# Cutting the contraction of the mask products in a latent attention from 128 rows to 96 and 32

## What was changed

The constant tile `rows` goes from 128 partitions to 96, `neg_k` from 128 to 96, and `neg_g` from 128 to 32. The latents' mask product (L1106) then contracts 96 rows and the tokens' product (L1111) 32 rows. What is left out of the sums was multiplied by zero. The host's layout makes the smaller arrays, and their loads move fewer bytes. The counts of instructions and the waits are as before.

```diff
@@ l1_attn, turned(u)
                         else:
                             products(nc, part, cols(G_AT + (4 * m + c) * P), (S.x_hi[:, token(u - B)], S.x_lo[:, token(u - B)]),
                                      last=False)
-                            last = nc.tensor.matmul(part, neg_g[:, 4 * m + c, :], rows[:, u % 2, :], start=False, stop=True)
+                            last = nc.tensor.matmul(part, neg_g[:, 4 * m + c, :], rows[0:PARTS, u % 2, :], start=False, stop=True)
                     last.then_inc(t_up, 1)
@@ build
-             ... ("la_rows", [P, 2, P], BF16),
-             ("la_negk", [P, 8, P], BF16), ("la_negg", [P, 8, P], BF16), ...
+             ... ("la_rows", [96, 2, P], BF16),
+             ("la_negk", [96, 8, P], BF16), ("la_negg", [32, 8, P], BF16), ...
@@ layout
     at = np.arange(P)
-    rows = np.zeros((P, 2, P), f)
-    rows[32:96] = np.where(at[None, :] % 64 >= np.arange(64)[:, None], 0.0, -1e30)[:, None, :]
+    rows = np.zeros((96, 2, P), f)
+    rows[32:] = np.where(at[None, :] % 64 >= np.arange(64)[:, None], 0.0, -1e30)[:, None, :]
     L["la_rows"] = rows.astype(bf16)
-    k = np.zeros((P, 8, P), f)
+    k = np.zeros((96, 8, P), f)
     k[:32] = np.arange(32)[:, None, None] // 2 == np.arange(8)[None, :, None] * 2 + at[None, None, :] // 64
-    L["la_negg"] = k.astype(bf16)
-    k[32:96] = (np.arange(64)[:, None] == at[None, :] % 64)[:, None, :]
+    k[32:] = (np.arange(64)[:, None] == at[None, :] % 64)[:, None, :]
     L["la_negk"] = k.astype(bf16)
+    L["la_negg"] = k[:32].astype(bf16)
```

More of the change, by code:

```diff
@@ L2384, in build @@
              ("la_hi", [P, 2560], F16), ("la_lo", [P, 2560], F16), ("la_w", [P, 2560], F32), ("la_rope", [P, 2, P], F32),
-             ("la_mask", [P, 512], BF16), ("la_own", [P, 16], F32), ("la_ath", [P, 8, 8, 18], F16), ("la_atl", [P, 8, 8, 18], F16), ("la_rows", [P, 2, P], BF16),
-             ("la_negk", [P, 8, P], BF16), ("la_negg", [P, 8, P], BF16), ("lg_hi", [P, 772], F16), ("lg_lo", [P, 772], F16),
+             ("la_mask", [P, 512], BF16), ("la_own", [P, 16], F32), ("la_ath", [P, 8, 8, 18], F16), ("la_atl", [P, 8, 8, 18], F16), ("la_rows", [96, 2, P], BF16),
+             ("la_negk", [96, 8, P], BF16), ("la_negg", [32, 8, P], BF16), ("lg_hi", [P, 772], F16), ("lg_lo", [P, 772], F16),
              ("lg_w", [P, 772], F32), ("lg_bgk", [P, 4], F32), ("lg_wo", [P, 2, P], F32), ("lg_norm", [P, 1], F32),
```

## What the kernel has to compute

```python
B, T, C = x.shape                       # 8, 256, 128
H, L, cs = (N_HEAD, N_LATENTS, CHUNK)   # 16, 64, 128
D = C // H
scale = 1.0 / math.sqrt(D)
k = (x @ W_k.T).reshape(B, T, H, D)
v = (x @ W_v.T).reshape(B, T, H, D)
cos, sin = _rope_cos_sin(T, D, ROPE_THETA)
k = _apply_rope(k, cos, sin)
gates = jax.nn.softmax((x @ W_g.T).reshape(B, T, H, L) * scale, axis=-1)
q = jnp.transpose(latent_queries, (0, 2, 1, 3))
nc = T // cs
kc = jnp.transpose(k, (0, 2, 1, 3)).reshape(B, H, nc, cs, D)
vc = jnp.transpose(v, (0, 2, 1, 3)).reshape(B, H, nc, cs, D)
scores = jnp.einsum('zhld,bhncd->bhnlc', q, kc) * scale
causal = jnp.arange(cs)[None, :] <= jnp.arange(L)[:, None]
scores = jnp.where(causal[None, None, None], scores, -jnp.inf)
probs = jax.nn.softmax(scores, axis=-1)
attn = jnp.einsum('bhnlc,bhncd->bhld', probs, vc)
weighted = jnp.einsum('bhld,bthl->bthd', attn, gates)
out = weighted.reshape(B, T, C) @ W_p.T
```

## Baseline

| what | value |
| --- | --- |
| median of 3 runs (lowest to highest) | 1941.38 us (1941.01 to 1944.79) |
| profiled execution: its time, span of the trace | 1944.79 us, 1943.0 us |
| PE, PEld, DVE, ACT, POOL busy over the span | 1717.3, 1073.9, 1521.2, 1261.3, 445.9 us |
| PE, DVE, ACT busy from 475 to 490 us (a stretch of token units) | 14.86, 12.74, 10.06 of 15 us |
| granted TensorE clock in that stretch | 1.00 |
| starts of the first product of `turned` of two token units in a row | 503.50 and 506.89 us |
| products L1111, first and last start | 128, from 458.5 to 512.0 us |
| product with `neg_g` and its weight load, mean | 219 and 98 ns |

### Its profile

One profiled execution on the slowest core, in us unless ns is written; L12 is line 12 of the kernel. 1 busy time (PEld: TensorE's weight loads), 2 busy tenths in 40 slices (PEclk: granted clock), 3 DMA queues, 4 the chain that ended last, 5 costly groups with the idle time before them and its releaser, 6 DMA issues. The chain is left out here.

```text
span 1943.0 us, 46435 instructions
## 1 busy us (share of the span) xinstructions
PE 1717.3 (88%) x16709; PEld 1073.9 (55%) x16714; DVE 1521.2 (78%) x3697; ACT 1261.3 (65%) x3334; POOL 445.9 (23%) x576
## 2 busy tenths in 40 slices
PE   5999977969779999957769999999968999999786
PEld 4999973437634444435544444444436665666454
DVE  4444457968779999878779999999977877788575
ACT  5666646856646655565458888888856666666675
POOL 1000000318411211110012212212123434335333
PEclk9999988969879999969869999999988999999898
DMA  3200005400034444100046666666620000000000
GB/s 81 91 4 4 4 13 212 168 1 2 2 118 159 154 164 169 73 0 1 0 143 244 221 232 228 222 235 223 229 82 23 1 22 23 22 1 1 1 11 15
DMA packets 52317, 174.88 MB, mean 90 GB/s; under 512 B 7232, under 2 KB 32832, under 8 KB 34752
## 3 DMA queue, kind: packets, MB, share of 16 engines
q1 hardware_dynamic: 51008, 170.81, 24.4%
q10 hardware_dynamic: 1152, 1.90, 0.3%
HBM read 168.17 MB, written 2.95 MB: 88 GB/s over the span
## 5 line engine op out<-in xcount | busy, mean ns | idle before, releaser
L864 DVE TENSOR_TENSOR ps<-ps,m_comb 128x512 f32<-128x512 f32 x520 | 363.4, 699 | 22.9 <-DMA m_comb<-m_shares 7.1
L849 DVE TENSOR_TENSOR m_hwlo<-ps,m_hwhi 128x512 f16<-128x512 f32 x520 | 354.0, 681 | 0.3
L825 ACT ACTIVATE m_hwhi<-ps 128x512 f16<-128x512 f32 x520 | 308.3, 593 | 21.3 <-DVE ps L864 19.7
L831 ACT ACTIVATE ps<-ps 128x512 f32<-128x512 f32 x388 | 225.8, 582 | 80.4 <-PE ps L781 80.3
L754 POOL CAST m_whi<-m_stage 128x256 f16<-128x256 f32 (+1 forms) x130 | 55.6, 428 | 902.8 <-PE ps L787 632.7
L781 PE MATMUL ps<-x_hi,m_whi 128*128 128x512 f16 x652 | 249.3, 382 | 9.8 <-DVE m_hwlo L849 5.8
L781 PE MATMUL ps<-x_lo,m_whi 128*128 128x512 f16 x652 | 249.2, 382 | 0.0
L781 PE MATMUL ps<-x_hi,m_wlo 128*128 128x512 f16 x652 | 249.1, 382 | 0.0
L463 DVE TENSOR_TENSOR rn_s_lo<-rn_s_full,rn_s_hi 128x32 f16<-128x32 f32 x512 | 98.5, 192 | 134.2 <-ACT rn_s_full L420 134.2
L787 PE MATMUL ps<-m_hwhi,m_whi 128*128 128x512 f16 x520 | 197.5, 380 | 0.3 <-DVE m_hwlo L849 0.2
L787 PE MATMUL ps<-m_hwlo,m_whi 128*128 128x512 f16 x520 | 197.3, 379 | 0.0
(11 more groups left out here) (452 smaller groups left out, 4034.1 us busy)
## 6 DMA issues: line engine op xcount, KB each, us to landing
m_comb<-m_shares SPq DMA_DIRECT2D x128, 1024.0 KB, 5.1
m_stage<-in_m_w SPq DMA_DIRECT2D x97, 128.0 KB, 4.5
m_stage<-in_m_w SPq DMA_DIRECT2D x33, 192.0 KB, 4.6
kept_lj_w<-in_lj_w SPq DMA_DIRECT2D x6, 1024.0 KB, 4.8
kept_lq_w<-in_lq_w SPq DMA_DIRECT2D x1, 1600.0 KB, 7.9
kept_la_w<-in_la_w SPq DMA_DIRECT2D x1, 1280.0 KB, 5.7
rn_rows<-in_L_attn_rows SPq DMA_DIRECT2D x4, 256.0 KB, 4.3
rn_xs<-rn_xn_hi SPq DMA_DIRECT2D x32, 32.0 KB, 1.9
```

Source lines behind the costliest of these rows:

```text
L825: nc.scalar.activation(hw_hi[:, k % HB, :], weighted(k), ACT.Copy).then_inc(hi_done, 1)
L831: nc.scalar.activation(acted(k), ps[:, 4, :] if gated else bank(k), func).then_inc(act_done, 1)
L849: nc.vector.tensor_tensor(hw_lo[:, k % HB, :], weighted(k), hw_hi[:, k % HB, :], ALU.subtract)\
L864: nc.vector.tensor_tensor(weighted(k), bank(k), comb[:, s, n * QW:(n + 1) * QW], ALU.mult)\
```

## Expected

The token units' loop through TensorE and ScalarE in the first-layer attention was taken as the bound. 15 switches of 0.1 us less 0.1 slack, over 16 units, add 22 us to 1941.4: 1963.5 us, between 1953 and 1974.

## On the chip

The edit cost 1.2% of the run time.

The changed kernel takes 1966.7 us (median of 4 runs, 1965.0 to 1968.15) against 1941.8 us before, 24.9 us slower. The time before is the median of four runs, one more than before the forecast. The ratio of the run times is 1.0125, with a 95% interval of 1.0107 to 1.0143. The profiled execution took 1969.57 us, its span is 1967.8 us.

What follows compares the result with a forecast made beforehand.

Steps and rivals of the forecast that it cites:

- What bounds the place: Token part of first-layer attention: last mask product, two exponentials, copy of maxima, next unit's products form a loop setting the 3.39 us period.
- the slack of 0.1 us: In the token unit's loop, PE finishes about 0.1 us ahead of ScalarE, taken off the 1.5 us added per unit.
- The price of a switch: Between token products of 128 and 32 rows, each change of array shape costs 0.095 to 0.105 us extra.
- The count: Token unit's loop: 8 switches in and 7 out, 15 x 0.1 = 1.5 us, less about 0.1; 16 x 1.4 = 22 us.
- The 96-row products: Mask products cut to 96 rows should keep the full shape; unproven, bounded by two switches a half-unit, 3.2 us.
- The rival: 32-row product keeps full array configuration, or drain hides behind weight load: time stays 1941.4 us; within 0.2% given 0.12.

## Looking back

### Why the prediction was right

**Main cause.** In these kernels TensorE pays about 0.1 us whenever the shape of its array changes between two products, here between 128 rows and 32 (a switch). The attention handles its tokens in 16 units of 128, each with eight mask products, which add the negated maxima to the scores. The change put a switch on either side of every one of these 128 products, in a loop that TensorE and ScalarE fill together. A mask product and the three full ones before it took 0.43 us instead of 0.225, a unit 4.84 us instead of 3.39, and the attention 23.6 us more. With the same products at 96 rows the kernel took 1944.72 us, where the kernel before took 1944.64 beside it, and at 64 rows 1970.24 us. At 32 rows but with four of them in a row, so that 3 switches instead of 15 lie in a unit's loop, it took 1946.13 us, where the kernel before took 1944.01.

**What bounds the place.** The forecast said that a loop sets the period of 3.39 us: mask products, two exponentials of ScalarE, the copy of the maxima, the next products. That held, with the slack of 0.1 us that the forecast took off because TensorE finished ahead of ScalarE. Before the change ScalarE was still at the exponentials of the unit's first half when the last mask product came, and started the second half's 0.38 us behind it; after the change it had been idle for 0.59 us and started 0.26 us behind it. The following part of the loop shrank by 0.11 us. In two of the 15 steps between units, where TensorE also makes products of the output, there was no such slack: they grew by 1.57 us, from 3.85 to 5.42.

**The price of a switch.** It was put at 0.095 to 0.105 us from the one transpose in the same unit that already used fewer columns of the array (0.15 us in and 0.16 us out, where full products are 0.055 us apart), and at 0.09 us from a pair of 2-row products in the last block. Measured: 1.56 us for 15 switches, 0.104 us each. The first of these is a change in columns and the second one in rows, and both prices held for a change to 32 rows. The Trainium skill says in TensorEngine Tiling (Array Packing), Tiling Modes, that changing the tiling mode, not just the tile, drains TensorE. The traces agree that a change of the array's shape costs time, and put it at 0.10 us. They also show that at a switch the next weight load starts 0.01 us or less ahead of its own product, and 0.05 us ahead between products of one shape. How much of the 0.10 us is a drain and how much is the load that no longer runs ahead was not separated.

**The count.** The forecast counted 15 switches a unit inside the loop, 8 in and 7 out, since the one behind the last mask product had been paid already by the narrow transpose. That distance was 0.15 us before and is 0.16 after. It made that 1.4 us a unit, and 1.45 was measured; over 16 units it wrote 22 us (16 x 1.4 is 22.4), and 23.3 was measured from the first to the last mask product (76.8 against 53.5 us).

**The 96-row products.** The change also cut to 96 rows the mask products of the eight units of latents that come ahead of the tokens. That these keep the full shape was an open point with a bound of 3.2 us. They cost nothing that shows: a kernel with all mask products at 96 rows ran at 1.0001 of the time before (0.9992 to 1.0011).

**What of the 24.9 us is left.** 23.6 us are the attention's, from its first to its last exponential (104.1 against 80.5 us). The other 1.2 us between the two profiled executions lie elsewhere, -1.9 us ahead of it and +3.1 us behind it, where no instruction changed. In the stretch with the start of the last block the granted clock was lower in the second trace. The busy times of that stretch in the kernel before and then in the kernel after (columns: stretch, its length, busy us and instructions of PE, PEld, DVE, ACT, POOL, granted clock, DMA share, GB/s):

```profile
1810.00:1830.00 20.00, 11.47 (x104) 7.84 (x102) 10.78 (x39) 18.92 (x53) 5.30 (x6) 0.94 0.00 1
```

```profile
1833.00:1856.00 23.00, 14.90 (x103) 10.70 (x102) 10.64 (x37) 18.84 (x53) 5.30 (x6) 0.74 0.00 1
```

This is about the same work, at 0.94 and at 0.74 of the full clock, and takes 3 us more. The kernel with 64-row mask products speaks against the change as its cause: its attention was as long (104.4 us from the first to the last exponential, against 104.1), and all behind it took 1431.5 us, against 1430.6 before the change and 1433.7 after it. The start of the attention, too, wanders between 429.9 and 433.0 us over the seven traces. The rest is small beside the 95% interval of the ratio, which is 7 us wide (1.0107 to 1.0143), and why the clock differs stays open.

**The rival.** Had the 32-row product kept the full array or hidden its switch behind the weight load, the time would have stayed, as it does with 96 rows. Neither happened here: the distances of 0.15 and 0.16 us show the switch in full.

### What to carry to other kernels

A product of 128 columns that contracts 32 rows was no cheaper than one of 128 rows: four in a row were 0.055 us apart, like full ones. Standing alone between full products, one of 32 or 64 rows costs two changes of shape, 0.2 us at the full clock, nearly four times its own 0.055 us. Leave the zero rows in, or cut to no fewer than 96 rows (nothing between 64 and 96 was measured), or put the small products together so that the shape changes once for many. The price shows in no idle time and in no duration of a product. Read the distance between starts on TensorE, and look for a transpose or another narrow product in the trace of the kernel at hand, which gives the price before anything is built.

### What the runs showed of the hardware

- Products of 96 rows behave as those of 128 (0.05 to 0.06 us between starts), and products of 64 rows as those of 32 (0.15 us in, 0.16 us out). A change in rows costs the same as the change in columns that the transpose of the maxima makes (0.15 and 0.16 us).
- Within a group of four 32-row products the starts are 0.055 us apart; the price is paid at the ends of the group alone.
- A weight load starts 0.05 us ahead of its product when the shape stays, at 96 rows too, and 0.01 us or less ahead of it when the shape changes.
- A change of shape leaves no idle time in the profile: TensorE reads busy for 15.00 of 15 us with 183 products, against 14.86 us with 270.
